# Attention block on Trainium2: the last batch's output projection in one pass instead of one per group of heads

## The diff under test

The last batch no longer queues `OutProjPart` after each group; it calls `burst_outproj` after its attention, as the other batches do. `pace()` has nothing to emit in the last batch, and `OutProjPart` is no longer called.

```diff
             state = {"step": 0, "gate": False, "popped": 0.0}
-            total_items = (sum(w for w, _ in q1) + sum(w for w, _ in q2)
-                           + (4 if b + 1 < nb else NT * 4))
+            total_items = sum(w for w, _ in q1) + sum(w for w, _ in q2) + (4 if b + 1 < nb else 0)
...
                 if b + 1 < nb:
                     q2.append((1, lambda g=g, b1=b + 1, snap=tS.n: V_group(b1, g, snap)))
-                else:
-                    state["gate"] = True
-                    for tt in range(NT):
-                        q2.append((1, lambda g=g, tt=tt: OutProjPart(b, g, tt)))
...
             while q2:
                 q2.popleft()[1]()
-            if b + 1 < nb:
-                burst_outproj(b)
+            burst_outproj(b)
```

## The program it belongs to

```python
xn = layernorm(x)                                  # x: 32 x 2048 x 1024, float32
# attention, 16 heads, on normalised 6-component exterior products
L_q = exterior(xn @ W1_q.T, xn @ W2_q.T)
L_k = exterior(xn @ W1_k.T, xn @ W2_k.T)
scores = einsum('bqhc,bkhc->bhqk', L_q, L_k @ J6.T) * 6**-0.5
attn = softmax(where(causal, scores, -inf))
v = (xn @ W_v.T + b_v)                             # 16 heads x 64
attn_out = einsum('bhqk,bkhd->bqhd', attn, v) @ W_out.T + b_out
# linear layer on real and imaginary halves, weights from small tensors
ffn = concat([xr @ Wr.T - xi @ Wi.T, xr @ Wi.T + xi @ Wr.T]) + bias
y = x + attn_out + ffn
```

## Where the time went without the edit

| | |
|---|---|
| time, median of 3 runs | 5080.69 us (5077.1 to 5082.13) |
| profiled execution | 5065.6 us |
| its span, slowest core (5) | 5064.6 us |
| granted TensorE clock, mean of core 5 | 0.651 |
| PE busy / ACT busy / DVE busy | 2888.7 / 1474.1 / 1450.6 us |
| stores y<-ost from the GpSimd queue | 176 of 512.0 KB, 5.1 us from issue to landing |

### Profiler output for the unedited kernel

The page is one execution under the profiler, slowest core; times in us unless marked ns, Lnnn a source line. Parts: engine busy times, 40 slices in busy tenths (PEclk is TensorE's granted clock), DMA queues, the critical chain, the costliest instruction groups (busy, mean ns, idle before and its releaser), DMA issues.

```text
span 5064.6 us, 36523 instructions; the slowest of 8 cores (5027.4 to 5064.6 us)
## 1 busy us (share of the span) xinstructions
PE 2888.7 (57%) x10528; PEld 979.5 (19%) x10528; DVE 1450.6 (29%) x2945; ACT 1474.1 (29%) x1729; POOL 170.3 (3%) x242
## 2 busy tenths in 40 slices
PE   1147655566656755565557655566557663646464
PEld 0114211122113311121114211112114210111110
DVE  0643433332223333322223333323223212021211
ACT  0000044443331044443330044433330151515151
POOL 3000000000000100000000100000000101010101
PEclk9977855567657855567667855567667755555555
DMA  7100310112100401112100410111100404040404
GB/s 76 50 21 1 129 36 26 32 52 67 46 9 7 69 30 32 32 54 69 38 7 7 73 32 26 31 63 65 34 7 7 67 11 73 11 71 13 71 13 69
DMA packets 95595, 205.45 MB, mean 41 GB/s; under 512 B 42528, under 2 KB 45736, under 8 KB 95408
## 3 DMA queue, kind: packets, MB, share of 16 engines
q0 software_dynamic: 62816, 98.45, 10.7%
q1 hardware_dynamic: 32592, 104.68, 6.8%
HBM read 114.36 MB, written 94.90 MB: 41 GB/s over the span
## 4 chain that ended last, share of the span: by engine, by line
PE 41%; DMA 25%; DVE 14%; ACT 11%; issue 8%; POOL 0%; DVEq 0%; SPq 0%; ACTq 0%; POOLq 0%
PE O L576 16%; DMA y<-ost 11%; DMA cdiv<-rscr 9%; PE S L536 6%; PE F L383 5%; ACT exps L559 4%; PE F L416 3%; DVE oT L614 3%; DMA rscr<-cdiv 3%; ACT cdiv L598 3%; ACT cdiv L596 3%; PE F L423 2%; PE F L309 2%; DVE exps L567 1%; DVE stat L267 1%
## 5 line engine op out<-in xcount | busy, mean ns | idle before, releaser
L559 ACT ACTIVATE exps<-S 128x1024 bf16<-128x1024 f32 (+3 forms) x1280 | 1119.5, 893 | 2334.4 <-PE O L576 1608.4
L576 PE MATMUL O<-exps,vaug 128*65 128x512 bf16 (+3 forms) x2560 | 1038.7, 507 | 849.0 <-DVE oT L614 494.5
L536 PE MATMUL S<-fqp,fkp 6*128 6x512 bf16 (+3 forms) x2560 | 617.9, 491 | 429.7 <-ACT exps L559 422.9
L576 PEld LDWEIGHTS O<-exps,vaug 128*65 128x65 bf16 x2560 | 231.9, 136 | 1290.5 <-issue 1270.7
L614 DVE TENSOR_TENSOR oT<-O,cdiv 64x512 bf16<-64x512 f32 x256 | 175.0, 684 | 916.3 <-DMA cdiv<-rscr 906.9
L536 PEld LDWEIGHTS S<-fqp,fkp 6*128 6x128 bf16 x2560 | 141.3, 97 | 1145.5 <-issue 1140.2
L567 DVE TENSOR_TENSOR exps<-exps,tri 128x256 bf16<-128x256 bf16 x512 | 143.4, 291 | 734.4 <-ACT exps L559 732.0
L383 PE MATMUL F<-wv,xnT 128*128 128x256 bf16 x2048 | 247.4, 279 | 0.6 <-DVE vaug L395 0.2
L456 PE MATMUL F<-wout,oT 128*128 128x512 bf16 x256 | 119.5, 621 | 220.7 <-DVE ost L467 211.0
L295 PE MATMUL F<-idt,xnst 128*128 128x128 f32 x512 | 120.9, 415 | 174.4 <-DVE xnst L282 174.4
L485 PE MATMUL S<-wout,oT 128*128 128x512 bf16 x768 | 184.2, 399 | 58.6 <-DVE ost L494 58.6
(11 more groups left out here) (75 smaller groups left out, 2120.8 us busy)
## 6 DMA issues: line engine op xcount, KB each, us to landing
y<-ost POOLq DMA_DIRECT2D x176, 512.0 KB, 5.1
xst<-x SPq DMA_DIRECT2D x64, 512.0 KB, 4.1
x2st<-x SPq DMA_DIRECT2D x64, 512.0 KB, 4.1
cdiv<-rscr SPq DMA_DIRECT2D x128, 256.0 KB, 3.6
wv<-wvT POOLq DMA_DIRECT2D x8, 256.0 KB, 20.1
wout<-woutT POOLq DMA_DIRECT2D x8, 256.0 KB, 21.0
tascr<-qk SPq DMA_DIRECT2D x16, 128.0 KB, 1.7
rscr<-cdiv SPq DMA_DIRECT2D x128, 4.0 KB
```

What stands on the lines that cost most here:

```text
L536: tS.inc(TE.matmul(S_ps[:, ss * 1024 + j * 512 + soff: ss * 1024 + j * 512 + 512], fk_pad[32 * m4:32 * m4 + 6, kt * 128:kt * 128 + 128], f ...
L559: sS.inc(SE.activation(e_out, e_in, AF.Exp))
L576: ins = TE.matmul(O4[:, j * 512 + off:(j + 1) * 512], vaug[:, kt * 1040 + h * 65: kt * 1040 + h * 65 + 65], exp_sb[:, ss * 1024 + j * 512 ...
```

## A guess before measuring

The prediction took the last batch's four projection bursts to be bound by chained accumulating stores, with attention standing still. 5080.7 us less 261 for three bursts plus 14 for a longer last one gave 4834 us, between 4812 and 4854.

## Measured

Faster: a run takes 5.1% less time than it did.

The changed kernel takes 4821.09 us (median of 8 runs, 4809.5 to 4824.76) against 5080.55 us before (median of 8, 5070.76 to 5084.67). The ratio is 0.9487, 95% interval 0.9476 to 0.9498: 259.5 us less. The profiled span is 4820.4 us, on core 1.

A forecast was written before the change was run, and what follows sets the result against it.

The forecast's parts named there:

- the sum: Whole kernel: 5080.7 us less 261 for three vanished bursts plus 14 for a longer last burst, giving 4834 us.
- a burst hides nothing: Last batch's projection bursts: attention stands still meanwhile, ScalarE busy 4.0 of 93 us, so each holds attention up about 87 us.
- Bound by its stores: Last batch's projection bursts: every accumulating store waits for the store before it, 5.9 us apart, and that sets the pace.
- The growth of the last burst: Projection behind the last batch's attention: first tile later and tiles slower at half clock, 6 to 25 us, say 14.
- the first tile: Last burst: with 16 matmuls instead of 4 before its store, the first tile comes about 6 us later.
- tiles at half clock: Last burst: 16 matmuls take about 7 us, above a store's 5.9, so each tile adds about 1 us.
- this case: Last burst at full clock: 16 matmuls take 3.61 us, so the stores bound again.
- The opposite outcome: Last batch: stores were hidden after all, and the exposed end burst adds 20 us, for 5100 us; slower had chance 0.01.
- the large term: Last batch: three bursts between groups vanish, each holding attention up about 87 us, so 261 us go.
- the small one: Last burst: its growth after the change, put at 14 us from a range of 6 to 25.

## Looking back

### Why the prediction was right

4834 us was predicted, between 4812 and 4854; 4821 was measured, and 259.5 us were gained where the sum had 247.

**Main cause: three of four stretches in which attention stood still are gone.** Before, TensorE's program held 16 parts of the output projection in a row after a group's attention. Each part ended in an accumulating store of 512 KB that waited for the store before it, 5.9 us from one to the next. With two halves of staging, copies, PSUM and then the in-order TensorE stood behind that chain, and so did the exponentials on ScalarE. From the start of the last batch's attention to the first matmul of its last projection it was 963 us, and is 696 now: 267 us in three bursts, 89 us each. What is left is four groups of 174 us at a granted clock of 0.50, so the attention itself stayed as it was, as forecast. The prediction had 87 us from the distance of two bursts (262.2) less about 175 for a group's attention, and that reading was right to 2 us.

**That a burst hides nothing** was right in the main, and experiments bear it out. With the same 64 stores spread one in about five key tiles over the next group's attention, the kernel took 4917 us where the one before, run beside it, took 5118: 201 us came without removing any store (ratio 0.9604, against 0.9487 for the change). With all 64 put behind the attention, nothing was gained (5138 us, ratio 1.004), though attention then ran unbroken. So neither the traffic of 48 stores nor the broken attention was the price. It was a chain of parts with nothing beside it.

**"Bound by its stores"** was right as the bound, but it isn't the whole price. With 48 stores left out, the parts staying, the kernel gained 131 us: a part fell from 5.9 to 2.91 us. The other half, 136 of the 267 us by subtraction and 140 by 3 x 16 x 2.91, is four matmuls and the two copies behind them, one after the other in two PSUM banks at half clock. The change takes that off too: the matmuls of all four groups now sum up in PSUM, are copied out once, and run inside the chain of the 16 remaining stores. With two stores in flight instead of one, the gain was 109 us, a part took 3.87 us, and the stores moved about 130 GB/s instead of 86 to 89: the wait on the store before was the bound, not what the DMA engines could move.

**The growth of the last burst was mis-sized.** The sum had 14 us: 6 for the first tile, which leaves 8 for tiles at half clock. It measured 7: 93 us before from the first projection matmul to the end, 100 after. The first store comes 7.3 us after the first matmul instead of 3.3 (5.21 us of matmuls for a whole tile): 4 us of the 6 that the sum had for it. The second follows after 6.9 us instead of 5.6, 1.3 us more, for a reason that stays open, and the other 14 distances are 5.77 us instead of 5.64, 1.8 us in all. For the tiles that were to take 7 us at half clock there is no cost to be seen, since TensorE didn't stay at 1.2 GHz. The granted clock was 0.50 at the first matmul and 1.00 by 3.6 us later, within the first tile. Five tiles in a row took 19.01 us, at a mean granted clock of 0.89 in that stretch, less than five stores, and the stores bound again. The prediction had named this case without betting on it. The Trainium skill ("TensorE: Matmul & The Clock Gate", What's actually happening) says that the throttled clock is the default and activity releases it; the trace of this burst agrees, 0.50 in the attention before and 0.85 over the burst; the attention, busy 64% of its time at 0.50, doesn't show it.

**The opposite outcome**, 5100 us with stores that had been hidden after all, had its test in the idle ScalarE of the burst windows (4.0 of 93 us busy) and fell. 247 against 259.5 us: 6 us of the difference are the three bursts at 89 instead of 87, 7 the last burst. So the closeness of the forecast is not luck: the large term was right to 3%, and the small one erred by half.

### What to carry to other kernels

Work that is queued "to overlap" overlaps only if it is emitted between the pieces that it should hide under: look in the trace whether the other engines stay busy in that stretch. Here spreading the parts was worth 201 us and summing them in PSUM at the end, with a quarter of the stores, 259.5, each against its own runs of the kernel before. Where a chain of equal stores sets the pace, compare the distance between issues with the time to landing: if they are the same but for half a microsecond, the chain waits for completion, and fewer or overlapping stores help. A removed burst is priced by the period of the bursts less the stretch between them.

### What the hardware showed

- Attention kept TensorE busy 446 of 696 us by the trace, and the granted clock stayed at 0.50, half speed, all through; the burst behind it was busy 64 of 101 us, about the same share, at 0.85. The attention with four projection matmuls every five or so key tiles was granted 0.62 to 0.66. But bursts of such groups of four, each followed by a wait for the copies, were busy 31 of 48 us with the stores left out and stayed at 0.50. So in these rows the busy share alone doesn't tell the clock. The last burst differs from both in that it opens with 80 projection matmuls in a row; whether that or the kind of matmul decides was not tried.
- An accumulating store of 512 KB took 5.2 us from issue to landing alone (median) and 5.5 us with a second in flight, so two moved half as much again, about 130 GB/s against 86 to 89. The Trainium skill ("DMA: Bandwidth & Descriptors", Anatomy of one DMA) gives 2.0 us plus bytes at 436 GB/s for a DMA issued from GpSimd, an estimate of 3.2 us for this size. The measurement is 2 us longer. Plain stores of the same size from the same queue, in the batches before, took 4.1 us (median on core 1 of the changed kernel, 2.9 to 7.5). Accumulating stores spread over the attention, one in about 12 us, still took 5.3 us. So an estimate for the add is about 1 us; what the eight cores storing at once cost was not tried.
